# A new order of work on every engine of a two-layer graph kernel

## What was changed

The pipeline has four slots after the last block in place of six, and each engine's slot is put in a new order. On VectorE the selection follows the third map of a slot, with the one-hot columns and the update ahead of it. The stores of the transposed columns in the head are issued by ScalarE, only one map is loaded at the start and three more between the stores, and the terms of a node's own column are worked out in the second slot. The half that holds a tile's own columns is now always its first.

```diff
         late = [t for t in range(NT) if LATE and t % LATE == LATE - 1]
         seen = [h for h in range(2 * NT) if h // 2 not in late]
         unseen = [h for h in range(2 * NT) if h // 2 in late]
-        SLOTS_N = NS + 6
+        SLOTS_N = NS + 4
 
         def place(h):
             return seen.index(h) if h in seen else None
+
+        def side(h):
+            return h % 2 ^ h // NT
 
         with nc.Block() as block:
             @block.sync
...
                         else:
                             sp.wait_ge(d_y, n + 1)
                             sp.wait_ge(a_nz, n + 1)
-                    sp.dma_start(X[h % 4][:, :], adj[t * P:(t + 1) * P, (h % 2) * HALF:(h % 2 + 1) * HALF]).then_inc(
+                    sp.dma_start(X[h % 4][:, :], adj[t * P:(t + 1) * P, side(h) * HALF:(side(h) + 1) * HALF]).then_inc(
                         x_in[h % 4], 16)
 
                 def bias_row(dst, src):
                     sp.dma_start(dst, src.rearrange("(o n) -> o n", o=1).to_broadcast([P, src.shape[0]])).then_inc(b_in, 16)
 
-                for h in range(4):
-                    x_load(h)
+                x_load(0)
                 bias_row(BB[:, 0:F], b_ih[2 * F:3 * F])
                 bias_row(BB[:, F:3 * F], b_ih[0:2 * F])
                 bias_row(BB[:, 3 * F:4 * F], b_hh[2 * F:3 * F])
...
                 sp.dma_start(B1[0:1, :], b1.rearrange("(o n) -> o n", o=1)).then_inc(b_in, 16)
                 for k in range(16):
                     sp.wait_ge(p_ht, k + 1)
-                    sp.dma_start(ht_d[:, k * 512:(k + 1) * 512], hTq[k % 4][:, :]).then_inc(p_htout[k % 4], 16)
+                    if k in (5, 9, 13):
+                        x_load(k // 4)
                     if k % 2:
                         q = k // 2
                         sp.dma_start(h_d[:, q * 8:(q + 1) * 8, :], H[:, q * 8:(q + 1) * 8, :]).then_inc(p_hout, 16)
...
                         g_out[q % 2], 16)
 
                 for n in range(SLOTS_N):
-                    for h in (4 * n + 4, 4 * n + 5, 4 * n + 6):
+                    if 0 <= n - 4 < NS:
+                        g_store(n - 4)
+                    for h in (4 * n + 4, 4 * n + 5):
                         if h < 2 * NT:
                             x_load(h)
-                    if 0 <= n - 2 < NS:
-                        rows_load(n - 2)
-                    if 4 * n + 7 < 2 * NT:
-                        x_load(4 * n + 7)
-                    if 0 <= n - 5 < NS:
-                        g_store(n - 5)
+                    if 0 <= n - 1 < NS:
+                        rows_load(n - 1)
+                    for h in (4 * n + 6, 4 * n + 7):
+                        if h < 2 * NT:
+                            x_load(h)
 
                 def late_load(k):
                     t = unseen[k] // 2
...
                     nc.gpsimd.tensor_tensor(rstd, ve, half, ALU.pow).then_inc(g_rs, 1)
 
                 def own_columns(t):
-                    q, u, h = t // 2, t % 2, 2 * t + t // 32
+                    q, u, h = t // 2, t % 2, 2 * t
                     at = t * P % HALF
                     n = place(h)
                     if n is None:
...
                 for n in range(SLOTS_N):
                     if n < NS:
                         own_columns(2 * n)
+                    if 0 <= n - 2 < NS:
+                        hidden_low(n - 2)
                     if 0 <= n - 3 < NS:
-                        hidden_low(n - 3)
-                    if 0 <= n - 4 < NS:
-                        deviation_2(n - 4)
+                        deviation_2(n - 3)
                     if n < NS:
                         own_columns(2 * n + 1)
                     if 0 <= n - 1 < NS:
...
                     act.wait_ge(p_tr, k + 1)
                     wait(act, p_htout[k % 4], k // 4 * 16)
                     nc.scalar.activation(hTq[k % 4][:, :], TP[k % 2][:, :], ACT.Relu).then_inc(p_ht, 1)
+                    act.wait_ge(p_ht, k + 1)
+                    act.dma_start(ht_d[:, k * 512:(k + 1) * 512], hTq[k % 4][:, :]).then_inc(p_htout[k % 4], 16)
 
                 def features(k):
                     act.wait_ge(p_wh, k + 1)
...
                     column(2 * q + 1)
                     features(2 * q)
                 features(15)
-                act.wait_ge(p_self, 6)
-                nc.scalar.activation(WS[:, :], z0, ACT.Exp).then_inc(p_exp, 1)
 
                 def nonzeros(h):
                     n = place(h)
...
                     nc.scalar.activation(GT[q % 2][:, :], GQ[:, 0:256], ACT.Copy).then_inc(a_g, 1)
 
                 for n in range(SLOTS_N):
+                    if 0 <= n - 3 < NS:
+                        gate_values(n - 3)
                     if n < NS:
                         nonzeros(4 * n)
-                    if 0 <= n - 4 < NS:
-                        candidate(n - 4)
+                        nonzeros(4 * n + 1)
+                    if n == 1:
+                        act.wait_ge(p_self, 6)
+                        nc.scalar.activation(WS[:, :], z0, ACT.Exp).then_inc(p_exp, 1)
                     if 0 <= n - 1 < NS:
                         offsets(n - 1)
                     if 0 <= n - 3 < NS:
-                        hidden_high(n - 3)
-                        attended_high(n - 3)
-                    if n < NS:
-                        nonzeros(4 * n + 1)
-                    if 0 <= n - 3 < NS:
-                        gate_bias(n - 3)
+                        candidate(n - 3)
+                    if 0 <= n - 2 < NS:
+                        edge_weights(n - 2)
                     if 0 <= n - 1 < NS:
                         row_steps(n - 1)
-                    if 0 <= n - 3 < NS:
-                        attended_columns(n - 3)
-                    if 0 <= n - 5 < NS:
-                        normed_columns(n - 5)
+                    if 0 <= n - 2 < NS:
+                        hidden_high(n - 2)
+                        gate_bias(n - 2)
                     if n < NS:
                         nonzeros(4 * n + 2)
+                    if 0 <= n - 3 < NS:
+                        normed_columns(n - 3)
                     if 0 <= n - 2 < NS:
-                        edge_weights(n - 2)
-                    if 0 <= n - 3 < NS:
-                        gate_values(n - 3)
-                    if 0 <= n - 5 < NS:
-                        rows_out(n - 5)
+                        attended_high(n - 2)
                     if n < NS:
                         nonzeros(4 * n + 3)
+                    if 0 <= n - 3 < NS:
+                        rows_out(n - 3)
+                    if 0 <= n - 2 < NS:
+                        attended_columns(n - 2)
                 for k, h in enumerate(unseen):
                     act.wait_ge(x_in[k % 4], (NT // 2 + k // 4 + 1) * 16)
                     act.wait_ge(a_nz, len(seen) + k)
...
                                                              X1[q % 2][:, u * F:(u + 1) * F], ALU.mult, ALU.add)
                     ins.then_inc(d_xg, 1)
 
-                dve.wait_ge(p_ev, 16)
...
+                def self_terms():
+                    dve.wait_ge(p_ev, 16)
...
                 for n in range(SLOTS_N):
                     if n < NS:
...
                         top(2 * n - 2)
                         top(2 * n - 1)
                         decode(n - 1)
+                    if n == 1:
+                        self_terms()
+                    if 0 <= n - 3 < NS:
+                        gate_sum(n - 3)
                     if n < NS:
                         ones_of(4 * n + 1)
+                    if 0 <= n - 2 < NS:
+                        scores(n - 2)
+                    if 0 <= n - 1 < NS:
+                        compare(n - 1)
                     if 0 <= n - 3 < NS:
-                        attended_scale(n - 3)
-                    if 0 <= n - 5 < NS:
-                        normed(n - 5)
-                    if 0 <= n - 3 < NS:
-                        attended_low(n - 3)
+                        update(n - 3)
+                    if 0 <= n - 2 < NS:
+                        onehot(n - 2)
                     if n < NS:
                         ones_of(4 * n + 2)
                     if 0 <= n - 1 < NS:
-                        compare(n - 1)
+                        select(n - 1)
+                    if 0 <= n - 3 < NS:
+                        normed(n - 3)
                     if 0 <= n - 2 < NS:
-                        scores(n - 2)
-                    if 0 <= n - 4 < NS:
-                        update(n - 4)
+                        attended_scale(n - 2)
                     if n < NS:
                         ones_of(4 * n + 3)
                     if 0 <= n - 2 < NS:
-                        onehot(n - 2)
-                    if 0 <= n - 1 < NS:
-                        select(n - 1)
-                    if 0 <= n - 3 < NS:
-                        gate_sum(n - 3)
-                    if 0 <= n - 5 < NS:
-                        own_rows(n - 5)
```

(67 more changed lines are left out.)

## What the kernel has to compute

```python
h = maximum(layernorm(x), 0)                      # layer 0: attention, then a gated update
Wh = h @ W
e = leaky_relu(Wh @ a[:F] + (Wh @ a[F:]).T, 0.2)
att = softmax(where(adj > 0, e, -9e15), axis=1)
gi, gh = (att @ Wh) @ w_ih.T + b_ih, h @ w_hh.T + b_hh      # split in r, z, n
r, z = sigmoid(i_r + h_r), sigmoid(i_z + h_z)
n = tanh(i_n + r * h_n)
x = x + (1 - z) * n + z * h
h = maximum(layernorm(x), 0)                      # layer 1
x = x + adj @ (h @ W1.T + b1)
```

## Baseline

| | before |
|---|---|
| median of 3 runs (lowest, highest) | 1506.16 us (1504.57, 1512.09) |
| profiled execution: its own time, its span | 1509.69 us, 1507.5 us |
| busy: VectorE, GpSimd, TensorE, ScalarE | 1074.5, 888.7, 865.3, 637.9 us |
| DMA share of the stretch 400 to 600 us | 0.86, at 321 GB/s |
| VectorE, one map (L675) | 2290 ns, 96 times |
| VectorE, comparison (L743, L745), block of four maps | 1.22 us and 0.99 us |
| ScalarE, one map (L519) | 3621 ns, 96 times |
| GpSimd, gathers (L420) | 320 times, 443.8 us busy, 250.1 us idle before them |

### One profiled run, no edit

How to read it: one execution, slowest core, us unless ns; L and a number is a source line. 1 busy time by engine, 2 the same in 40 slices (tenths; PEclk the granted TensorE clock), 3 DMA queues, 4 the chain that set the end, 5 groups by cost and what they waited for, 6 DMA issues and landing times.

```text
span 1507.5 us, 16072 instructions
## 1 busy us (share of the span) xinstructions
PE 865.3 (57%) x4427; PEld 581.4 (39%) x4427; DVE 1074.5 (71%) x3658; ACT 637.9 (42%) x754; POOL 888.7 (59%) x818
## 2 busy tenths in 40 slices
PE   2666577666766776677666765675533333333333
PEld 2523344334433443344333443444423333333333
DVE  8357778888888888878887888786555555565554
ACT  2464455365454553546536455452122222222221
POOL 6215655665566456655665556545177777777775
PEclk8876878878888888788887898887655555555555
DMA  9989888988887889888897899752266666666663
GB/s 373 303 349 370 324 307 310 359 301 326 336 332 279 315 304 355 294 295 321 312 343 265 309 364 334 275 205 49 81 231 230 230 228 229 226 228 224 219 234 122
DMA packets 85535, 417.94 MB, mean 277 GB/s; under 512 B 16577, under 2 KB 50626, under 8 KB 64962
## 3 DMA queue, kind: packets, MB, share of 16 engines
q1 hardware_dynamic: 63810, 373.81, 64.2%
q0 software_dynamic: 20480, 42.48, 12.4%
q10 hardware_dynamic: 1152, 0.59, 0.1%
HBM read 395.74 MB, written 21.07 MB: 276 GB/s over the span
## 4 chain that ended last, share of the span: by engine, by line
DVE 26%; PE 24%; issue 19%; POOL 17%; DMA 11%; ACT 1%; SPq 1%; DVEq 0%; ACTq 0%
POOL H L420 15%; PE ACC L1178 10%; DMA H<-projected_rows,IDX 7%; PE ACC L1062 6%; DVE Y L675 4%; DVE H L935 4%; DVE H L802 3%; PE ACC L1090 2%; DMA h_columns<-ATF 2%; DVE KS L683 2%; PE GP L1122 1%; POOL H L468 1%; PE GP L1125 1%; DVE EQ L759 1%; DVE PR L763 1%
## 5 line engine op out<-in xcount | busy, mean ns | idle before, releaser
L420 POOL DMA_INDIRECT H<-projected_rows,IDX x320 | 443.8, 1387 | 250.1 <-DVE IE L770 162.3
L468 POOL DMA_INDIRECT H<-layer_rows,IDX x320 | 308.8, 965 | 105.0 <-issue 104.7
L1062 PE MATMUL ACC<-Y,DW 128*128 128x512 fp8e4 x768 | 276.6, 526 | 153.0 <-DVE KS L683 93.7
L519 ACT ACTIVATE H<-X 128x4096 uint8<-128x4096 uint32 x96 | 347.6, 3621 | 11.3 <-DMA h_rows<-H 7.7
L1178 PE MATMUL ACC<-H 128*128 128x128 f32 x640 | 158.3, 434 | 255.8 <-issue 189.2
L1178 PEld LDWEIGHTS ACC<-H 128*128 128x128 f32 x640 | 141.3, 329 | 272.8 <-issue 221.8
L622 ACT ACTIVATE H<-X 128x4096 uint8<-128x4096 uint32 x32 | 115.8, 3617 | 285.1 <-DMA X<-in_adj_dram 285.1
L675 DVE TENSOR_SCALAR Y<-X 128x4096 fp8e4<-128x4096 f32 x96 | 219.5, 2290 | 10.1 <-DMA X<-in_adj_dram 10.1
L1062 PEld LDWEIGHTS ACC<-Y,DW 128*128 128x128 bf16 x768 | 89.2, 125 | 287.1 <-DVE KS L683 99.8
L427 POOL TENSOR_TENSOR few<-few 128x2 f32<-128x2 f32 x32 | 52.2, 1630 | 180.0 <-DVE few L852 180.0
L943 DVE TENSOR_TENSOR H<-ACC,WG 128x128 f32<-128x128 f32 x64 | 18.7, 292 | 188.5 <-PE ACC L1178 188.5
(11 more groups left out here) (183 smaller groups left out, 1449.4 us busy)
## 6 DMA issues: line engine op xcount, KB each, us to landing
X<-in_adj_dram SPq DMA_DIRECT2D x160, 2048.0 KB, 9.0
H<-projected_rows,IDX POOLq DMA_INDIRECT x320, 6.3
H<-layer_rows,IDX POOLq DMA_INDIRECT x320, 3.9
projected_rows<-WG SPq DMA_DIRECT2D x16, 262.0 KB, 9.4
H<-in_xb_dram SPq DMA_DIRECT2D x8, 512.0 KB, 8.4
h_columns<-ATF SPq DMA_DIRECT2D x16, 256.0 KB, 9.6
h_rows<-H SPq DMA_DIRECT2D x8, 512.0 KB, 9.4
R<-in_xb_dram SPq DMA_DIRECT2D x32, 128.0 KB
```

Source lines behind the costliest of these rows:

```text
L420: nc.gpsimd.indirect_dma_start(GB[q % 3][:, e, :], None, tab_d, bass.IndirectOffsetOnAxis(ap=IDX[:, 2 * KT5 * q + e:2 * KT5 * q + e + 1], ...
L468: nc.gpsimd.indirect_dma_start(GR[t % 6][:, e, :], None, g_d, bass.IndirectOffsetOnAxis(ap=IDX[:, KT5 * t + e:KT5 * t + e + 1], axis=0)).t ...
L519: nc.scalar.activation(J8, Xu[h % 4], ACT.Sign, accum_out=NZ[:, h:h + 1]).then_inc(a_nz, 1)
L1062: ins = nc.tensor.matmul(V[u], DW[:, 8 * d + k, :], half_row[:, k * GROUPS:(k + 1) * GROUPS], start=(d == 0 and k == 0), stop=False, skip_ ...
```

## Timing with the edit

Run time went up by 4.6%.

The changed kernel takes 1579.46 us (median of 10 runs, 1564.75 to 1585.1) against 1510.22 us for the kernel before (median of 10 runs, 1504.57 to 1512.09): a ratio of 1.0457, with an interval from 1.0426 to 1.0488. It is 69 us slower. The profiled execution took 1576.59 us with a span of 1574.8 us.

The account below looks back on a forecast made before the run. The prediction took one loop of waits through gathered rows, scores and selection to set the pace. Pairs -10 us, head 8 us off and drain perhaps 2 us off made -20 us: 1486 us, range 1445 to 1520 us.

Parts of the forecast that it names:

- A loop of gather, landing, scores and selection sets the pace: Mid-kernel: scores wait for rows, selection for scores, gathers for selection; two blocks take 61.24 us, and the change keeps this.
- The way from the scores to the next gather would be 11.4 and 9.3 us: Mid-kernel, full and two-map block: comparison (about 1.4 us) comes in, a selection wait goes; 20.7 against 20.3 us.
- The wait of 1.98 us for the expansion on TensorE: Mid-kernel, VectorE's selection: its 1.98 us wait goes, since the expansion no longer stands behind the gates.
- Four or five gathers in a pair would collide with a map that VectorE writes, where five did: GpSimd's gathers: one issued during a map write takes 2.91 us, not about 1.0; earlier selection may mean fewer.
- The pair would take 60 to 62 us: Mid-kernel, a full and a two-map block from gather to gather: say -0.6 us on 16 pairs, -10 us.
- The slower side, by normed columns that hold VectorE in the two-map slot, 1528 us: Two-map block: VectorE held longer than the gathers take, 2 us more per pair, 32 us; chance of slower 0.22.
- 8 us off the head: Kernel's start: column stores, one landing after 12.72 us behind four map loads, speed up with one load; 8 us saved.
- 2 us off the drain: Kernel's end: both drains are chains of latencies, so the shorter pipeline gives perhaps 2 us.

## Looking back

### Why the prediction was wrong

The main cause: the change let map loads (2 MB each) go out in the few microseconds in which the last gathered rows of every second block land: ScalarE's maps, which free the buffers, moved in its slot, and in the block looked at each load goes out 0.07 us after one of them. (Which step of the new order delays these maps was not tried alone.) Those rows then came 6.82 us after the last gather in place of 2.53 us; since scores, selection and the next gather stand one behind the other in a loop, each of these blocks became 4.37 us longer (28.15 to 32.52 us). From the first block's first gather to the last block's, the profiled executions took 995.38 us in place of 930.63 us, which is 64.75 of the 67.3 us between them (69 us between the medians). With two loads held back until the rows were in, the changed kernel took 1522.23 us against 1502.96 us for the kernel before beside it, with a landing of 2.77 us; with one load moved to the end of the gathers in the kernel before, that kernel went from 1507.89 to 1541.67 us, with a landing of 6.84 us. ("Landing" is the time from the end of a block's last gather to VectorE's scores; an even block has four maps on VectorE, an odd one two, and two blocks make a pair.)

- **A loop of gather, landing, scores and selection sets the pace: right.** In odd blocks VectorE waited 5.19 us for the rows. When VectorE was freed of its wait for the normed columns, its wait for rows grew from 66.9 to 110.4 us (between 200 and 900 us) and the kernel got slower, 1598.02 us.
- **The way from the scores to the next gather would be 11.4 and 9.3 us: right in size, in part by luck.** It was 11.46 and 9.35 us, against 10.21 and 9.60 us before: 1 us more per pair, where 0.4 us was forecast. The wait of 1.98 us for the expansion on TensorE went away as forecast. The forecast's own terms don't give its figures: the 10.10 us read before, plus 1.4 us for the comparison, is 11.5, and the 10.17 us, less 1.98 and plus 1.4, is 9.6, 21.1 us in all and not 20.7; and the 1.4 us stands in no row shown before.
- **Four or five gathers in a pair would collide with a map that VectorE writes, where five did: right in direction, and the gain was larger.** About three did (3.2 in place of 5.0 slow gathers, of over 2.4 us, per pair). From the first gather's start to the last one's end, a pair of blocks fell from 33.80 to 30.48 us.
- **The pair would take 60 to 62 us: wrong, and this is the step that failed.** The sum put the change of the landing at nothing, without a reason, and never asked what would be in the DMA engines at that moment. The time between last gather and scores went from 7.12 to 13.86 us per pair (4.59 and 2.53 to 7.04 and 6.82 us), which swallowed the 3.3 us that the shorter gathers gave back and, with the 1 us behind the scores, left 65.15 us in place of 60.73 us. The part that lengthened the pair is the odd block's: in even blocks VectorE itself comes only 0.86 us ahead of the rows. With the two loads held back the pair took 61.44 us, inside the forecast. The trace of the kernel before had the sign of it: the DMA engines moved 39 GB/s while an odd block's rows came in, against 265 to 339 GB/s after.
- **The slower side, by normed columns that hold VectorE in the two-map slot, 1528 us: the wait was there, the price was not.** With ScalarE's two steps swapped that wait fell from 32.7 to 6.9 us and brought nothing; with the two loads held back it stayed, at 36.1 us, and the kernel got 50 us back.
- **8 us off the head: wrong in sign, a small term.** The forecast rested on a store of the transposed columns that landed after 12.72 us; the median of these stores hardly moved, 9.2 us in place of 9.6 us. The first gather starts at 116.80 us in place of 112.32 us. In both kernels ScalarE's first map waits for the stores of the normalised rows, which land 15.7 us after their issue in place of 9.4 us (the table's 13.1 us in place of 9.4 us), and it starts 4.08 us later. What makes these stores land later was not tried. ScalarE's first map in its timeline, before and after:

```profile
79.21 3.62 ACT L519 ACTIVATE H<-X 128x4096 uint8<-128x4096 uint32 x1 [7.70 <-DMA h_rows<-H]
```

```profile
83.29 3.62 ACT L523 ACTIVATE H<-X 128x4096 uint8<-128x4096 uint32 x1 [31.23 <-DMA h_rows<-H]
```

- **2 us off the drain: of that size, but not shown.** From the last block's first gather to the end it is 462.6 us in place of 464.6 us (1574.8 less 1112.18, and 1507.5 less 1042.95). The kernel before with one load moved, whose drain is the old one, took 463.1 us there, so that one profile each can't tell 2 us.

Of the 69 us, the two held loads give back 50. The other 19 hold the head's 4.5 us and some 8 us of the loop (938.26 us in place of 930.63 us from the first block's first gather to the last block's); the runs don't divide the rest. The mean granted clock of TensorE between 200 and 900 us was 0.83 before, 0.76 after and 0.78 with the two loads held, so that it hardly came back with the 50 us; whether it is a part of the other 19 us was not tried.

The Trainium skill says in "DMA: Bandwidth & Descriptors", under "Issuing engines are not separate DMA queues", that transfers started by ScalarE, SyncE or GpSimd run on the same 16 DMA engines and interleave there, whichever engine started them. The traces agree: GpSimd's rows took 2.5 to 2.8 us beside idle DMA engines and 6.8 us beside SyncE's map loads.

### What to carry to other kernels

When an order of work changes, ask of every small transfer that a loop waits for what bulk loads will be in flight beside it; the buffers' release sets that, so that a step moved on ScalarE can slow a gather of GpSimd. Take the landing time from the trace with the DMA share of the same stretch, and don't carry it over to a new order unchanged. If a bulk load is early for its use, a wait that holds it until the small transfer has landed can be cheap: here it was worth 50 us, and between 200 and 900 us no engine waited for a map with it.

### What the runs showed of the hardware

The last rows of ten gathers of 128 rows each landed 2.5 to 2.8 us after the last gather's end where the DMA engines moved 26 to 39 GB/s, and 6.8 us after it where map loads filled them (share 0.85 to 1.23). These are means over odd blocks; the windows are of one block each. One load put later, to the end of the gathers, moved it all the way (2.53 to 6.84 us), and two loads held back brought it back (6.82 to 2.77 us).

An engine that came early slowed another: freeing VectorE sooner put more map writes beside the gathers (3.0 slow gathers per odd block in place of 2.2), and the time from the first gather's start to the last one's end went from 16.35 to 17.90 us in odd blocks. In the whole changed kernel all 48 gathers of over 2.4 us overlap a map of VectorE in time, and none of the 257 that overlap none took more than 1.05 us. In its timeline of GpSimd two gathers of block 15 stand beside a map of VectorE (606.45 to 608.74 us and 610.27 to 612.56 us), and the one between them does not.

```profile
606.15 2.71 POOL L424 DMA_INDIRECT H<-projected_rows,IDX  x1 [0.30 <-issue]
609.17 0.94 POOL L424 DMA_INDIRECT H<-projected_rows,IDX  x1 [0.30 <-issue]
610.41 2.96 POOL L424 DMA_INDIRECT H<-projected_rows,IDX  x1 [0.30 <-issue]
```

The Trainium skill's "SBUF — State Buffer", under "Who interferes with whom", says that VectorE's tensor_scalar, in a two-port mode, and GpSimd share a port pair as an exclusive lock, so that the one that issues later waits until the other is done. The lengths agree with it: 0.94 us alone, 2.71 and 2.96 us beside a map of 2.29 us. The order is not shown: the first of these gathers starts in the profile 0.30 us ahead of its map, and yet it is the gather that gets longer. No run shows the lock itself, nor the mode in which the map was written.
